# Routing of block 2 inside block 3's hidden stage, and the last expert set loaded in two parts

**Profiler page.** One profiled execution on the slowest core, in us unless ns is written; L12 is line 12 of the kernel. 1 busy time (PEld: TensorE's weight loads), 2 busy tenths in 40 slices (PEclk: granted clock), 3 DMA queues, 4 the chain that ended last, 5 costly groups with the idle time before them and its releaser, 6 DMA issues. The chain is left out here.

```text
span 1022.0 us, 20745 instructions
## 1 busy us (share of the span) xinstructions
PE 940.2 (92%) x6686; PEld 571.0 (56%) x6750; DVE 675.5 (66%) x2002; ACT 726.5 (71%) x913; POOL 550.1 (54%) x485
## 2 busy tenths in 40 slices
PE   2797999999999999999999999989958999999993
PEld 1364444444444444444444455457646898898872
DVE  7787777887878887879787865646653644343331
ACT  4554999899999899998999985735513645545551
POOL 6647387767575767666666887201464423223311
PEclk9898999999999999999999999989986999999997
DMA  9597766754547544376466445771544322322323
GB/s 294 165 265 207 206 212 217 268 173 134 169 150 276 172 172 164 128 262 206 141 228 214 160 169 212 273 326 42 189 144 165 66 44 49 60 44 45 49 34 98
DMA packets 74298, 168.43 MB, mean 165 GB/s; under 512 B 13586, under 2 KB 42386, under 8 KB 68242
## 3 DMA queue, kind: packets, MB, share of 16 engines
q1 hardware_dynamic: 50354, 97.99, 29.5%
q0 software_dynamic: 19984, 67.93, 22.0%
q10 hardware_dynamic: 3856, 1.19, 0.5%
HBM read 120.84 MB, written 61.96 MB: 179 GB/s over the span
## 5 line engine op out<-in xcount | busy, mean ns | idle before, releaser
L1071 DVE CUSTOM_DVE_ANT_0 masked<-ps,maskA 128x512 f32<-128x512 f32 x512 | 346.2, 688 | 96.4 <-PE ps L1788 94.1
L1587 ACT ACTIVATE masked<-masked,negmax 128x2048 f32<-128x2048 f32 x128 | 256.6, 2005 | 33.5 <-DVE negmax L1077 30.6
L1788 PE MATMUL ps<-ks,qs 96*128 96x512 f32 x512 | 256.0, 534 | 13.1 <-DVE piecemax L1071 12.9
L1690 ACT ACTIVATE weights<-ps 128x1024 f32<-128x1024 f32 x256 | 248.5, 1009 | 19.7 <-PE ps L1813 19.2
L1811 PE MATMUL ps<-qs,ks 98*128 98x512 f32 x512 | 225.8, 500 | 0.6 <-DMA qs<-shift_lo 0.5
L1813 PE MATMUL ps<-maskB,identb 128*128 128x512 bf16 x448 | 176.0, 393 | 0.0
L1788 PEld LDWEIGHTS ps<-ks,qs 96*128 96x128 f32 x512 | 98.9, 193 | 96.2 <-DVE piecemax L1071 81.3
L957 POOL DMA_INDIRECT sum_rows<-y,ids x39 | 60.2, 1543 | 153.7 <-DVE y L1302 129.4
L1825 PE MATMUL ps<-weights,v_all 128*32 128x256 f32 x2048 | 137.1, 385 | 0.0
L797 POOL TENSOR_SCALAR maskB<-adjB 128x1024 bf16<-128x1024 int32 x32 | 116.5, 3642 | 37.4 <-DMA adjB<-in_adjT 34.0
L1813 PEld LDWEIGHTS ps<-maskB,identb 128*128 128x128 bf16 x512 | 50.0, 98 | 127.8 <-issue 125.3
(11 more groups left out here) (231 smaller groups left out, 1158.6 us busy)
## 6 DMA issues: line engine op xcount, KB each, us to landing
expert_rows<-pad_rows POOLq DMA_DIRECT2D x73, 272.0 KB, 5.9
split_weights<-whl POOLq DMA_DIRECT2D x36, 512.0 KB, 3.4
adjA<-in_adj SPq DMA_DIRECT2D x16, 1024.0 KB, 7.5
adjB<-in_adjT SPq DMA_DIRECT2D x32, 512.0 KB, 5.6
wall<-split_weights SPq DMA_DIRECT2D x16, 1024.0 KB, 16.3
wch<-in_w1T POOLq DMA_DIRECT2D x14, 512.0 KB, 5.6
wch<-in_w2T POOLq DMA_DIRECT2D x14, 512.0 KB, 5.9
xr<-expert_rows SPq DMA_DIRECT2D x16, 272.0 KB, 2.8
```

Of the source, the lines that this page charges most:

```text
L1071: dve.tensor_tensor_reduce(masked[:, a % 2, k * 512:(k + 1) * 512], ps[:, u % 2, :], maskA[:, a, k * 512:(k + 1) * 512], 1.0, NO_EDGE, ALU ...
L1587: act.activation(masked[:, a % 2, :], masked[:, a % 2, :], ACT.Exp, bias=negmax[:, h % 2, a:a + 1], accum_out=rowsum[:, h % 4, a:a + 1]).t ...
L1690: act.activation(weights[:, j % 4, :, :], ps[:, 2 + 2 * (j % 2):4 + 2 * (j % 2), :], ACT.Exp).then_inc(weights_ready, 1)
L1788: pe.matmul(ps[:, u % 2, :], qs[0:KR, h % 4, a * P:(a + 1) * P], ks[0:KR, h, k * 512:(k + 1) * 512], start=True, stop=True)\
```

**Old kernel.**

| what | value |
|---|---|
| median of three runs | 1026.53 us |
| profiled execution, span | 1022.0 us |
| TensorE busy | 940.2 us (92%) |
| 740 to 760 us: TensorE busy, granted clock | 15.46 us of 20, 0.91 |
| 760 to 780 us: TensorE busy, granted clock | 9.28 us of 20, 0.54 |
| 820 to 840 us: TensorE busy, granted clock | 20.00 us of 20, 1.00 |
| block 3's down product (`back`) starts | 743.46 us |
| gates of block 2, inside it | 747.49 us, 2.11 us long |
| VectorE adds block 3's second half of the sums | 757.97 us |
| row numbers of block 3 (`slots`) written by VectorE | 784.29 us |
| `low_rows(2)`, then `low_hidden(0)`, on VectorE | 789.54 us, 790.15 us |

**Reference program.**

```python
x = x + gnn(layernorm(x), h_target, adj)           # 2048 rows of 256, 8 heads, masked attention
#   inside gnn: ht = layer_norm(ht + ctx @ Wo + bo); return ht + gelu(ht @ W1) @ W2   # 256 -> 1024 -> 256
x_flat = layernorm(x)
gate_logits = x_flat @ gate_w.T                    # 8 experts
topk_vals, topk_idx = top_k(gate_logits, 2)
topk_w = softmax(topk_vals)
comb = zeros((T, 8)).at[arange(T)[:, None], topk_idx].add(topk_w)
for e in range(8):
    h = gelu(x_flat @ w1[e].T + b1[e], approximate=False)
    out = out + comb[:, e:e + 1] * (h @ w2[e].T + b2[e])
x = x + out
```

**Patch.** Block 2 is normalised, turned, gated, ranked and scattered inside block 3's hidden stage. `early_table` moves ahead of `ffn_sum(3, 0)`. `choose_first(1)` and `choose_second(1)` move ahead of `ffn_sum(2, 1)`. `send(3)` moves behind `low_hidden(0)` and `low_rows(2)`; `final_table` is parted into `ends_of_groups` and the rest, which moves into slot 1. The buffer of the hidden values is laid out by tiles, so that the first layer of expert 2's weights can be loaded over it one `down_done` earlier; the second layer has a semaphore of its own. Block 3's rows are turned into PSUM banks 4 and 5, and `ranks(3)` comes after six instead of four of the eight pieces of the first slot's first half. `load_rows` for the first two slots comes ahead of the store of block 3's sums.

```diff
@@ -263,7 +264,7 @@
         wall = at("wall", [P, E, 2, 2, DC * HE], F16, M_WALL)
         ffn_w = at("ffn_w", [P, 2, 2, DC * HE], F16, M_MASKA)
         gT = [wall[:, 1 + q, :, :, :].rearrange("p n k c -> p (n k c)")
-              .rearrange("p (w f t) -> p w f t", w=2, f=FC) for q in range(2)]
+              .rearrange("p (a w f t) -> p a w f t", a=TPB, w=2, f=FC) for q in range(2)]
         cT = at("cT", [P, 2, DC, TB], F32, M_ADJB)
         hb = at("hb", [P, NB, TPB, D], F32, M_ADJA)
         wo = at("wo", [P, DC, D], F32, M_MASKB)
...
@@ -353,12 +354,16 @@
                 sp.dma_start(dst[:, n, :, :].rearrange("p k c -> p (k c)"),
                              split_weights[s, n, :, :, :, :].rearrange("p k h c -> p (k h c)")).then_inc(done, 16)
 
+        def load_expert_layer(sp, e, n, done):
+            sp.dma_start(wall[:, e, n, :, :].rearrange("p k c -> p (k c)"),
+                         split_weights[e + 1, n, :, :, :, :].rearrange("p k h c -> p (k h c)")).then_inc(done, 16)
+
         def load_expert_set(sp, e):
             load_set(sp, wall[:, e, :, :, :], e + 1, experts_in)
 
         wo_in = sem("wo_in")
         ln2_in = sem("ln2_in")
-        bo_in = sem("bo_in")
+        bias_in = sem("bias_in")
         gw_in = sem("gw_in")
         cT_in = [sem("cT_in0"), sem("cT_in1")]
         hb_in = [sem(f"hb_in{b}") for b in range(NB)]
...
@@ -696,12 +701,16 @@
                 sp.wait_ge(down_done, 2 * 3)
                 load_expert_set(sp, 1)
                 store_x1(2)
+                sp.wait_ge(down_done, 2 * 4 - 1)
+                load_expert_layer(sp, 2, 0, experts_in)
                 sp.wait_ge(down_done, 2 * 4)
-                load_expert_set(sp, 2)
-                store_x1(3)
+                load_expert_layer(sp, 2, 1, last_in)
+                sp.wait_ge(x1_ready, TPB * NB)
                 for j in range(2):
                     load_rows(j)
-                sp.dma_start(b2b[:, :, :], b2.rearrange("e d -> (e d)").partition_broadcast(P)).then_inc(c_in, 16)
+                store_x1(3)
+                sp.wait_ge(bias_in, 32)
+                sp.dma_start(b2b[:, :, :], b2.rearrange("e d -> (e d)").partition_broadcast(P)).then_inc(bias_in, 16)
                 for j in range(2, SLOTS):
                     sp.wait_ge(xT_ready, j - 1)
                     sp.wait_ge(meta_ready, j - 1)
...
@@ -929,14 +938,15 @@
                 gap_power(0)
                 row_factors(1, 1)
                 pool.wait_ge(prefilled, 16 * (E * REGION // PR + 1))
-                scatter(0)
+                scatter(0, range(0, 3))
+                gap_power(1)
+                scatter(0, (3,))
                 row_factors(1, 2)
-                gap_power(1)
-                scatter(1)
+                scatter(1, range(0, 3))
                 gap_power(2)
-                scatter(2, range(0, 2))
+                scatter(1, (3,))
+                scatter(2)
                 row_factors(1, 3)
-                scatter(2, range(2, TPB))
                 gap_power(3)
                 for q in range(2):
                     for a in range(2):
...
@@ -1178,8 +1188,8 @@
                 def split_hidden(b, f):
 
                     dve.wait_ge(g_high, FC * b + f + 1)
-                    dve.tensor_tensor(gT[b % 2][:, 1, f, :], g32[f % 2][:, :], gT[b % 2][:, 0, f, :],
-                                      ALU.subtract).then_inc(g_split, 1)
+                    dve.tensor_tensor(gT[b % 2][:, :, 1, f, :], g32[f % 2][:, :].rearrange("p (a t) -> p a t", a=TPB),
+                                      gT[b % 2][:, :, 0, f, :], ALU.subtract).then_inc(g_split, 1)
 
                 def ffn_sum(b, r):
                     dve.wait_ge(down_done, 2 * b + r + 1)
...
@@ -1354,11 +1364,11 @@
                     for i, reach in enumerate((1, 2, 4, 8)):
                         then(dve.tensor_tensor(group[:, i + 1, E:E + G2], group[:, i, E:E + G2],
                                                group[:, i, E - reach:E + G2 - reach], ALU.add))
+                    then(dve.tensor_tensor(base[:, G2 + 1:2 * G2 + 1], base[:, 1:G2 + 1], base[:, 0:G2], ALU.subtract))
+
+                def final_table():
+                    G2 = 2 * E
                     ends = group[:, 4, E:E + G2]
-                    then(dve.tensor_tensor(base[:, G2 + 1:2 * G2 + 1], base[:, 1:G2 + 1], base[:, 0:G2], ALU.subtract))
-
-
-
                     pairs = group[:, 4, G2 - 1:G2]
                     mark(dve.tensor_scalar(tabf[:, 7, :], pair_of[:, 0:LATER], pairs, None, ALU.is_lt))
                     then(dve.tensor_scalar(spare[:, :], pairs, -float(NWIDE), 0.0, ALU.add, ALU.max))
...
@@ -1489,44 +1499,47 @@
                 ffn_sum(2, 0)
                 new_x(2, (0, 1))
                 new_stats(2, (0, 1))
+                choose_first(1)
+                choose_second(1)
                 ffn_sum(2, 1)
                 new_x(2, (2, 3))
-                for f in range(FC):
+                new_stats(2, (2, 3))
+                new_moments(2)
+                split_hidden(3, 0)
+                split_hidden(3, 1)
+                send(1)
+                for f in (2, 3, 4):
                     split_hidden(3, f)
-                    if f == 0:
-                        new_stats(2, (2, 3))
-                        new_moments(2)
-                    elif f == 1:
-                        choose_first(1)
-                    elif f == 2:
-                        choose_second(1)
-                    elif f == 5:
-                        send(1)
                 choose_first(2)
                 choose_second(2)
+                split_hidden(3, 5)
+                split_hidden(3, 6)
+                send(2)
+                split_hidden(3, 7)
+                early_table()
                 ffn_sum(3, 0)
                 new_x(3, (0, 1))
                 new_stats(3, (0, 1))
-                send(2)
                 ffn_sum(3, 1)
                 new_x(3, (2, 3))
                 new_stats(3, (2, 3))
                 new_moments(3)
-                early_table()
+                dve.memset(credit4[:, 0:1], 0.0).then_inc(y_ready, 1)
                 choose_first(3)
                 choose_second(3)
-                dve.memset(credit4[:, 0:1], 0.0).then_inc(y_ready, 1)
                 for j in range(2):
                     low_rows(j)
                     keep_meta(j)
+                low_hidden(0)
+                low_rows(2)
                 send(3)
-                low_rows(2)
-                low_hidden(0)
-                final_table()
-                dve.wait_ge(c_in, 32)
+                ends_of_groups()
+                dve.wait_ge(bias_in, 48)
                 for j in range(SLOTS):
                     if 0 < j < SLOTS - 2:
                         low_rows(j + 2)
+                    if j == 1:
+                        final_table()
                     if j + 1 < SLOTS:
                         low_hidden(j + 1)
                     weigh(j)
...
@@ -1719,14 +1732,15 @@
                 copy_xnT(1)
                 for f in range(FC):
                     hidden_high(3, f)
-                    if f in (4, 5):
-                        normalise_x(2, range(2 * f - 8, 2 * f - 6))
-                copy_xnT(2)
+                    if f == 2:
+                        normalise_x(2)
+                    elif f == 3:
+                        copy_xnT(2)
                 normalise_x(3)
                 copy_xnT(3)
                 for j in range(2):
                     high_rows(j)
-                act.wait_ge(c_in, 32)
+                act.wait_ge(bias_in, 32)
                 middle(0)
                 for j in range(SLOTS):
                     if j + 2 < SLOTS:
...
@@ -1877,7 +1891,7 @@
                     for f in range(FC):
                         for n, (g, w) in enumerate(((0, 0), (0, 1), (1, 0))):
                             mm = pe.matmul(ps[:, 4 + a // 2, a % 2 * D:(a % 2 + 1) * D],
-                                           gT[b % 2][:, g, f, a * P:(a + 1) * P], down(w, f),
+                                           gT[b % 2][:, a, g, f, :], down(w, f),
                                            start=(f == 0 and n == 0), stop=(f == FC - 1 and n == 2))
                     if a % 2:
                         mm.then_inc(down_done, 1)
...
@@ -1892,7 +1906,7 @@
                         pe.wait_ge(attn_added, 2 * NB)
                     for c in range(DC):
                         for a in range(TPB):
-                            mm = pe.transpose(ps[:, 2 + c, a * P:(a + 1) * P],
+                            mm = pe.transpose(ps[:, TURN_BANK[b] + c, a * P:(a + 1) * P],
                                               rows_of[b][:, a, c * P:(c + 1) * P], ident[:, :])
                     mm.then_inc(xnT_ready, 1)
 
...
@@ -1941,7 +1955,7 @@
                     w = wide(j) * P
                     pe.wait_ge(xT_split, j + 1)
                     for m in range(HC):
-                        if j == 0 and m == HC // 2:
```

(31 more changed lines are left out.)

**Estimate beforehand.** TensorE bounds the expert slots, waiting for routing before them. A first slot 0.7 to 3.5 us earlier, less 2.4 us given back at the fifth slot's turn, middle about -1, gave 1025.5 us, range 1021.5 to 1029.5.

**Effect.** Slower: a run takes 0.6% more time than it did.

The changed kernel takes 1030.48 us (median of 13 runs, 1027.58 to 1032.91); the kernel before, beside it, 1024.96 us (median of 13, 1020.94 to 1027.51). The ratio is 1.006, 95% interval 1.0046 to 1.0075: slower by about 6.1 us by the ratio (the two medians differ by 5.5 us). The profiled execution has a span of 1029.9 us, against 1022.0 us.

What follows compares the result with a forecast made beforehand.

Steps and rivals of the forecast that it cites:

- The late send: Slot stage: send(3) behind low_hidden(0) and low_rows(2) puts the fifth slot's turn 2.4 us later after the first slot's start.
- its first term: Start of the slots: block 3's slots are ready 15.5 us after the first slot's start, where it was about 6.
- the hoped-for shortening: Block 3's scatter: less than 2.4 us is given back if its eight issues come without the 2.61 us one.
- the sum: From the fifth slot's turn TensorE is full as before, so that turn's shift is the total: -2.7 to +1.7 us.
- The strongest contrary case: Clock falls in the hidden stage, block 3's scatter keeps full length: fifth slot's turn about 812, kernel 1029 us; slower 0.24.
- The gain ahead of the slots: Before the first slot: block 2's scatters issued near 758, rows ready, wait at 775.18 gone; 0.7 to 3.5 us gained.
- a side case: Block 3's down product: sums end 2 to 3 us later if TensorE's clock stays low in the broken-up hidden stage.

**Why the prediction was wrong.**

**The main cause.** The change puts VectorE's weights and row numbers for block 3 (`send(3)`) behind two operations of the first slots, one of which waits for ScalarE. The row numbers came 16.4 us after the first slot's start (797.01 - 780.65) instead of 6.1, block 3's scatter ended accordingly late, and TensorE stood 4.08 us for the fifth slot's rows; the matmuls behind the wait ran at a low clock and took 7.52 instead of 5.40 us. Against the kernel before, the fifth slot's turn came 3.2 us later after the first slot's start, and the turn and the product behind it took 2.6 us longer: 5.8 of the 6.1 us. With `send(3)` alone put back ahead of those two operations the kernel took 1025.72 us, 0.19% above the kernel before (1023.59 us beside it), instead of 0.60%. With the table put back too it took 1024.93 us, 0.11% above, an interval (-0.06 to 0.27%) in which no change can be told. With the slot stage of the change alone, and block 2's routing untouched, the kernel before became 0.44% slower (0.27 to 0.62%).

**The late send, foreseen but too small.** The prediction named this chain: the fifth slot's turn 33.5 us after the first slot's start, where it was 31.1, so 2.4 us given back. The trace has 34.3 us (814.94 - 780.65), 3.2 us later than before. The chain is 0.8 us longer than forecast, and that lies in its first term: the row numbers at 16.4 instead of 15.5 us, since the first slot's first half ran at a clock of 0.67 and took 8.21 us with the ranks in it, against 7.38 us at 0.75 in the kernel before. The rest was sized well: a wait of about 4 us (4.08), 10.9 us of scatter, 6.2 us from the last issue to the turn. The one long issue came again, 2.71 us (it began at 800.59, while VectorE ran `low_hidden(1)`, from 800.16 to 802.45), so the hoped-for shortening did not.

**The clock behind the wait, left out.** This step failed: the sum took the shift of the fifth slot's turn for the whole effect ("From then on TensorE is full as before") and put the clock behind the new wait at nothing. The granted clock was 1.00 in the product ahead of the wait and 0.71 in the one behind it, 0.50 from 816 to 820 us and 1.00 from 821 to 823. That cost 2.1 us there (7.52 - 5.40) and 0.5 us in the turn. The Trainium skill ("TensorE: Matmul & The Clock Gate", Part 1: The HAM clock gate) says that the reduced clock is the default and that activity lifts it to the full one. The trace agrees: behind 4.08 us without matmuls comes the half clock, and with the matmuls going on without a gap the full one. With the wait cut to 1.52 us the product behind it still ran at 0.75 and took 7.08 us; with a single wait of 1.06 us ahead of an earlier product nothing fell. Why the one wait lowered the clock and the other did not stays open; no run changed the length of a wait alone. The strongest contrary case, 1029 us, had the right chain and lacked this term, though it counted on a low clock elsewhere.

**The gain ahead of the slots, which did not come.** This is the second step that failed. The prediction expected the first slot 0.7 to 3.5 us earlier. Counted from the start of block 3's hidden stage it came 0.3 us later (51.06 against 50.74; three more executions with the same code up to there have 50.08 to 51.18). That block 2's rows lay ready was right: its last scatter was issued at 759.11 instead of 768.86, and TensorE no longer waited for rows from DRAM. But by the same count the down product began 4.8 us later (750.14 - 729.59 against 743.46 - 727.73), as its last operand stands behind `send(2)`, where the forecast had 4, and it ended 3.6 us later (763.30 against 757.82): behind the 5.00 us wait its 96 matmuls took 13.16 us at a clock of 0.80. The forecast had about the same end, and 2 to 3 us later in a side case. Of these 3.6 us, 1.8 came back as a shorter wait ahead of the turn of block 3's rows (6.95 against 8.74 us), as GpSimd made block 3's factors within 0.1 us of their input, and 1.5 between the gates and the first slot, where 3.05 us of waits for rows gave way to 1.93 us for VectorE's low part of them. Whether anything is left of the early routing's gain is inside the error of these runs: with `send(3)` and the table both put back the ratio is 1.0011, 0.9994 to 1.0027.

**The table.** That the late second part of the table could matter was not in the prediction. Whether it matters while `send(3)` is late cannot be told: with the table alone put back the kernel is 0.42% slower than before (0.24 to 0.60%), against 0.60% (0.46 to 0.75%). But once the row numbers are early it is the next condition: then the table, written at 804.98, held the fifth slot's turn to 808.70.

**The size of it.** The middle of the forecast was 1 us faster, the outcome 6.1 us slower. The terms of that difference of 7.1 us: 2.4 for the first slot's place (+0.3 instead of the middle of the forecast gain, -2.1), 0.8 for the chain, 2.6 for the clock, and 1.3 because the middle counted on most of the 1.6 us that a scatter without its long issue would have saved. The forecast's own bounds, -2.7 and +1.7, have their middle at -0.5 and not at -1.

**What to carry to other kernels.**

When an operation on one engine's list feeds a long chain of issues (here eight indirect DMAs, 10.9 us, plus about 6 us to the consumer), place it by the consumer's deadline, not by its own length of 2.3 us: behind an operation that waits for another engine it inherits that wait. Count the consumer's slack before moving such a call: here the last scatter moved 10.5 us later against the first slot's start (from 17.7 to 28.1 us), slack swallowed about 6 of them, and 4.08 us became a wait. Price a new wait of TensorE as the wait plus the slow matmuls behind it, here 4.08 us and 2.1 us.

**What the runs showed of the hardware.**

- A wait of TensorE of 1.52 us, after 5.40 us products at full clock, was followed by a product at 0.75 of the clock (7.08 us instead of 5.40). Waits of 3.33, 4.01 and 4.08 us were followed by 7.09, 6.73 and 7.52 us. A wait of 1.06 us was followed by 5.43 us. So the surcharge was 1.3 to 2.1 us behind all but the shortest and did not grow with the wait. These are single executions: the down product behind the same wait of 5.00 us took 13.16 us in one and 12.17 us in another.
- In each of the six profiled executions one of block 3's eight indirect scatters took 2.5 to 2.8 us on GpSimd instead of 0.97, at changing places. It is always the one that begins while VectorE runs `low_hidden`, a subtraction over 128x2048 elements of 2.29 us, and it ends 0.9 us after that operation: in the changed kernel the third (800.59 to 803.30; `low_hidden` from 800.16 to 802.45), with the table alone put back the seventh (804.86; `low_hidden` from 804.20). With `send(3)` alone put back a second `low_hidden` ran from 795.92 to 798.21, and the eighth scatter, begun at 796.98 inside it, took 2.09 us. The other scatters of block 3 took 0.97 to 1.26 us. No run moved the two apart on purpose, so the cause is not shown, only that they go together.
- From the last issue of a scatter its transfer took 2.44 us. The Trainium skill ("DMA: Bandwidth & Descriptors", Anatomy of one DMA — SWDGE (gpsimd) path) gives a fixed part of about 2.0 us plus the bytes over 436 GB/s; for 128 rows of 272 floats that is an estimate of 2.3 us. The trace comes close to it.
